# Nine chained adjacency products: sharing every loaded block between neighbouring products, with first layers folded into the products before

**Profile.** How to read it: one execution, slowest core, us unless ns; L and a number is a source line. 1 busy time by engine, 2 the same in 40 slices (tenths; PEclk the granted TensorE clock), 3 DMA queues, 4 the chain that set the end, 5 groups by cost and what they waited for, 6 DMA issues and landing times.

```text
span 1842.7 us, 21091 instructions
## 1 busy us (share of the span) xinstructions
PE 1795.8 (97%) x7584; PEld 1364.4 (74%) x7584; DVE 1438.7 (78%) x1439; ACT 1120.7 (61%) x1227; POOL 0.2 (0%) x4
## 2 busy tenths in 40 slices
PE   7999999999999999999999999999999999999997
PEld 3444457777788888777788788777878887887775
DVE  5999989898865655898776556998867657888887
ACT  6777766767655543666664445666654546666664
POOL 0000000000000000000000000000000000000000
PEclk9999999999999999999999999999999999999999
DMA  8888888888976665888877556888776657999995
GB/s 331 277 289 277 286 294 326 323 328 323 343 295 231 226 221 203 301 324 294 323 261 264 207 204 231 324 305 324 271 270 215 228 204 257 347 359 349 352 347 203
DMA packets 79184, 522.18 MB, mean 283 GB/s; under 512 B 9088, under 2 KB 15104, under 8 KB 16128
## 3 DMA queue, kind: packets, MB, share of 16 engines
q1 hardware_dynamic: 74880, 519.02, 78.1%
q10 hardware_dynamic: 4224, 2.10, 0.4%
HBM read 518.98 MB, written 2.10 MB: 283 GB/s over the span
## 4 chain that ended last, share of the span: by engine, by line
PE 71%; DVE 13%; DMA 6%; issue 5%; ACT 4%; DVEq 0%; ACTq 0%; SPq 0%
PE ps_main L673 14%; PE ps_main L674 14%; PE ps_main L675 14%; PE ps_main L690 10%; DVE a_lo L476 7%; PE ps_part L674 4%; PE ps_part L673 4%; PE ps_part L675 4%; ACT a_hi L377 4%; DMA raw<-in_a 3%; DMA raw<-in_at 3%; PE ps_rows L714 3%; PE ps_hid L735 2%; PE ps_hid L740 2%; DVE rows_out L612 1%
## 5 line engine op out<-in xcount | busy, mean ns | idle before, releaser
L476 DVE TENSOR_TENSOR a_lo<-raw,a_hi 128x2048 fp32r<-128x2048 f32 x428 | 974.8, 2290 | 262.9 <-ACT a_hi L377 257.7
L377 ACT CAST a_hi<-raw 128x2048 fp32r<-128x2048 f32 x428 | 813.3, 1909 | 250.3 <-PE ps_part L675 91.1
L673 PE MATMUL ps_main<-a_hi,x_hi 128*128 128x512 f32 x1712 | 711.2, 415 | 23.5 <-DVE a_lo L476 20.6
L674 PE MATMUL ps_main<-a_lo,x_hi 128*128 128x512 f32 x1712 | 669.3, 391 | 0.0
L675 PE MATMUL ps_main<-a_hi,x_lo 128*128 128x512 f32 x1712 | 669.3, 391 | 0.0
L673 PEld LDWEIGHTS ps_main<-a_hi,x_hi 128*128 128x128 f32 x1712 | 322.2, 188 | 124.8 <-DVE a_lo L476 30.6
L674 PEld LDWEIGHTS ps_main<-a_lo,x_hi 128*128 128x128 f32 x1712 | 322.5, 188 | 80.2 <-issue 18.7
L675 PEld LDWEIGHTS ps_main<-a_hi,x_lo 128*128 128x128 f32 x1712 | 322.0, 188 | 69.1
L690 PE MATMUL ps_main<-raw,x_in 128*128 128x512 f32 x512 | 226.5, 601 | 11.4 <-DMA raw<-in_at 11.4
L690 PEld LDWEIGHTS ps_main<-raw,x_in 128*128 128x128 f32 x512 | 97.3, 193 | 129.2 <-issue 116.9
L370 ACT ACTIVATE junk<-raw 128x512 bf16<-128x512 f32 x256 | 157.7, 617 | 43.4 <-DMA raw<-in_at 42.9
(11 more groups left out here) (89 smaller groups left out, 842.4 us busy)
## 6 DMA issues: line engine op xcount, KB each, us to landing
raw<-in_at SPq DMA_DIRECT2D x428, 1024.0 KB, 5.0
raw<-in_a SPq DMA_DIRECT2D x64, 1024.0 KB, 6.9
x_in<-in_x SPq DMA_DIRECT2D x8, 256.0 KB, 8.1
out<-rows_out ACTq DMA_DIRECT2D x8, 256.0 KB, 4.8
w_uv_W<-in_uv_W SPq DMA_DIRECT2D x3, 64.0 KB, 9.7
w_vu_W<-in_vu_W SPq DMA_DIRECT2D x3, 64.0 KB, 6.8
w_W_t<-in_W_t SPq DMA_DIRECT2D x1, 64.0 KB, 11.7
w_W_self<-in_W_self SPq DMA_DIRECT2D x1, 64.0 KB, 11.5
```

The costliest lines, as they stand in the source:

```text
L377: nc.scalar.copy(a_hi[:, place(slot, n, HALF), :], loaded).then_inc(act_groups, 1)
L476: nc.vector.tensor_tensor(a_lo[:, k, :], loaded, a_hi[:, k, :].bitcast(F32), ALU.subtract).then_inc(dve_groups, 1)
L673: nc.tensor.matmul(bank[:, :], tile(hi, jt), block_hi, start=first and j == 0, stop=False)
L674: nc.tensor.matmul(bank[:, :], tile(hi, jt), block_lo, start=False, stop=False)
```

**Starting point.**

| what | value |
|---|---|
| median of three runs | 1843.02 us (1839.47 to 1848.36) |
| span of the profiled execution | 1842.7 us |
| TensorE busy | 1795.8 us, 97% |
| VectorE busy | 1438.7 us, 78% |
| ScalarE busy | 1120.7 us, 61% |
| HBM read | 518.98 MB, 283 GB/s over the span |
| granted TensorE clock | 9 tenths or more in all 40 slices |
| shares of the chain of waits | PE 71%, DVE 13%, DMA 6%, issue 5%, ACT 4% |

**Reference program.**

```python
x = layernorm(x + relu(inv_deg * (a*adj + (1-a)*I) @ x @ W.T + b))                 # product 0
x = layernorm(x + x @ W_self + (adj @ x / deg) @ W_neigh)                          # product 1
u = x
for _ in range(3):                                                                 # products 2 to 6
    v = mlp_uv(adj @ u)      # three 128x128 layers, leaky_relu after each
    u = mlp_vu(adj @ v)      # the third u isn't used
x = layernorm(x + v)
x = layernorm(x + (adj / rowsum) @ x @ W_in + (adj.T / colsum) @ x @ W_out)        # products 7 and 8
```

**Patch.** A *visit* is one load of a block, a *turn* one use of it by one product. All neighbours among products 0 to 7 now share blocks: even products walk the chunks upwards, odd ones downwards, and each visit whose group is already new gives a second turn to the next product, one visit later (`LAG = 1`). Loads fall from 492 to 380; the turns stay at 576. In product 0 the 28 shared visits are split, and their first turn too uses the split form. The first layer of MLPs after the first is applied at the end of the MLP before (`W1` instead of a result in node space, `lin3` in its place). Transposed `x` comes from DRAM and isn't made on TensorE in product 0; `Prelu` on ScalarE takes the place of a bias on ScalarE and a maximum on VectorE. There are three raw buffers and five split ones (four of the five in product 0). All loops are unrolled.

```diff
-RING = 4
-HALF = 4
+RING = 3
+HALF = 5
+LAG = 1
...
+def groups_of(p, row):
+    if p == 0:
+        return list(range(row, NG)) + list(range(row))
+    if p == NPROD - 1:
+        return list(range(NG))
+    if p == NPROD - 2:
+        return list(range(row, NG))
+    return [row] + (list(range(row)) if p % 2 == 0 else list(range(NG - 1, row, -1)))
+
+def rows_of(p):
+    return list(range(NCH)) if p % 2 == 0 or p == NPROD - 2 else list(range(NCH - 1, -1, -1))
+
+def serves_next(p, row, g):
+    return p < NPROD - 2 and (g < row if p % 2 == 0 else g > row)
+
+def plan():
+    visits, turns = [], []
+    for p in range(NPROD):
+        late = []
+        for row in rows_of(p):
+            groups = groups_of(p, row)
+            shared = [g for g in groups if serves_next(p, row, g)]
+            for g in groups:
+                v = len(visits)
+                visits.append(Visit(v, p, row, g, p > 0 or g < row))
+                turns.append(Turn(v, p, row, g, False, g == groups[0], g == groups[-1]))
+                if g in shared:
+                    late.append(Turn(v, p + 1, row, g, True, g == shared[0], g == shared[-1]))
+                if late and late[0].v <= v - LAG:
+                    turns.append(late.pop(0))
+        turns += late
+    return visits, turns
...
+PE_STEPS = {
+    DIFF: dict(deg=1, rows=1),
+    MEAN: dict(turn=0, rows=1, own=2),
+    MLP_IN: dict(lin1=1, lin2=2, lin3=3, rows=4),
+    MLP: dict(lin2=2, lin3=3, rows=4),
+    MLP_NORM: dict(lin2=2, rows=3),
+    INMSG: dict(rows=1),
+    OUTMSG: dict(rows=1),
 }
...
+            for vis in VISITS:                                    # SyncE
+                v = vis.v
+                if v >= RING:
+                    before = VISITS[v - RING]
+                    if before.split:
+                        sp.wait_ge(lo_done, SPLITS[before.v] + 1)
+                    else:
+                        sp.wait_ge(acc_step, before.v + 1)
+                        sp.wait_ge(act_groups, before.v + 1)
+                        sp.wait_ge(pe_turns, GONE[before.v])
...
+                if vis.p == 0:                                    # VectorE
+                    wait_landed(dve, v)
+                    if i == 0:
...
+                    else:
+                        dve.wait_ge(acc_step, v)
+                        nc.vector.tensor_tensor(acc[:, :], acc[:, :], loaded, ALU.add).then_inc(acc_step, 1)
+                if vis.split:
+                    dve.wait_ge(act_groups, v + 1)
+                    nc.vector.tensor_tensor(a_lo[:, SLOT[v], :], loaded, a_hi[:, SLOT[v], :].bitcast(F32),
+                                            ALU.subtract).then_inc(lo_done, 1)
...
+                if u in NEEDS:                                    # TensorE, ahead of turn u
+                    if t.q:
+                        pe.wait_ge(x_done, ORDER[min(t.q, NPROD - 2) - 1, t.g] + 1)
...
+                product = split_product if vis.split else whole_product
+                for j in range(GJ):
+                    last = product(bank, t, j)
+                    if j == 1:
+                        for done, step in steps.get(2 * u + 1, []):
+                            epilogue(done, step)
+                last.then_inc(pe_turns, 1)
+                for done, step in steps.get(2 * u + 2, []):
+                    epilogue(done, step)
```

More of the change, by code:

```diff
@@ L52 @@
 NPROD = 9
[L55 to L66, removed]
-}
@@ L68 @@
[L68 to L106, removed]
@@ L109, in chunks @@
[L109 to L129, removed]
@@ L132, in slot_before @@
[L132 to L157, removed]
+DIFF, MEAN, MLP_IN, MLP, MLP_NORM, INMSG, OUTMSG = range(7)
@@ new lines @@
+KIND = [DIFF, MEAN, MLP_IN, MLP, MLP, MLP, MLP_NORM, INMSG, OUTMSG]
+LN_KINDS = (DIFF, MEAN, MLP_NORM, OUTMSG)
+MLP_KINDS = (MLP_IN, MLP, MLP_NORM)
+HIDDEN_KINDS = (MLP_IN, MLP)
+Visit = namedtuple("Visit", "v p row g split")
+Turn = namedtuple("Turn", "v q row g part first final")
+def groups_of(p, row):
[6 more added lines that the diff above has]
+    return [row] + (list(range(row)) if p % 2 == 0 else list(range(NG - 1, row, -1)))
@@ new lines @@
+VISITS, TURNS = plan()
+NV, NT = len(VISITS), len(TURNS)
+GONE = [0] * NV
+for _u, _t in enumerate(TURNS):
+    GONE[_t.v] = _u + 1
+NEEDS = {}
+for _u, _t in enumerate(TURNS):
+    NEEDS.setdefault((min(_t.q, NPROD - 2), _t.g, _t.q == 0 and VISITS[_t.v].split), _u)
+NEEDS = {u: k for k, u in NEEDS.items()}
+ENDS = [(t.q, t.row) for t in TURNS if not t.part and t.final]
+END_TURN = {(t.q, t.row): u + 1 for u, t in enumerate(TURNS) if not t.part and t.final}
+ORDER = {pr: e for e, pr in enumerate(ENDS)}
@@ new lines, with split_slots @@
+STARTS = {(t.q, t.row): u for u, t in reversed(list(enumerate(TURNS))) if not t.part and t.first}
+PARTS = [(t.q, t.row) for t in TURNS if t.part and t.final]
+PART_TURN = {(t.q, t.row): u + 1 for u, t in enumerate(TURNS) if t.part and t.final}
+PART_ORDER = {pr: j for j, pr in enumerate(PARTS)}
+def split_slots():
+    slot, earlier, holder, n = {}, {}, {}, 0
+    n0 = sum(w.split for w in VISITS if w.p == 0)
+    for w in VISITS:
+        if not w.split:
+            continue
+        s = n % (HALF - 1) if w.p == 0 else (n - n0) % HALF
+        slot[w.v], earlier[w.v] = s, holder.get(s)
+        holder[s], n = w.v, n + 1
+    return slot, earlier
@@ new lines, with visit_ticks @@
+SLOT, EARLIER = split_slots()
+SPLITS = {v: i for i, v in enumerate(SLOT)}
+def visit_ticks():
+    ticks = []
+    for w in VISITS:
+        if w.split:
+            t = 2 * GONE[EARLIER[w.v]] if EARLIER[w.v] is not None else 0
+        else:
+            t = 0
+        if w.v >= RING:
+            b = VISITS[w.v - RING]
+            t = max(t, ticks[b.v] if b.split else 2 * GONE[b.v])
+        ticks.append(max([t] + ticks[-1:]))
+    return ticks
+TICK = visit_ticks()
+VISITS_AT = {}
+for _w in VISITS:
+    VISITS_AT.setdefault(TICK[_w.v], []).append(_w)
@@ new lines, with steps_by_tick @@
+DVE_STEPS = {
+    DIFF: dict(mix=0, degree=1, sums=1, norm=3, lo=3),
+    MEAN: dict(agg=0, sums=1, norm=3, lo=3),
+    MLP_IN: dict(agg=0, lo=4),
+    MLP: dict(agg=0, lo=4),
+    MLP_NORM: dict(agg=0, sums=3, norm=4, lo=4),
+    INMSG: dict(agg=0, sums=1),
+    OUTMSG: dict(agg=0, sums=1, norm=3),
+}
+def steps_by_tick(table):
+    out = {}
+    for e, (p, row) in enumerate(ENDS):
+        for name, after in table[KIND[p]].items():
+            out.setdefault(2 * END_TURN[p, row] + after, []).append((e, name))
+    return out
@@ L158, in adj_resnorm, with count @@
+TICKS = range(2 * NT + 12)
+def count(kinds, e):
+    return sum(KIND[p] in kinds for p, _ in ENDS[:e])
+def adj_resnorm(nc, x, xt, at_blocks, a_blocks, mats, rows, cols, alpha, ident_d, out):
     with ExitStack() as ctx:
@@ L184, in adj_resnorm @@
[L184 to L190, removed]
+        x_hi = [sb(f"x_hi{i}", [P, JT * P], F32R) for i in range(2)]
+        x_lo = [sb(f"x_lo{i}", [P, JT * P], F32R) for i in range(2)]
+        partial = sb("partial", [P, NCH, CH])
+        agg, h1, h2, h3 = (sb(k, [P, CH]) for k in ("agg", "h1", "h2", "h3"))
@@ L263, in adj_resnorm @@
         prep = sem("prep")
-        stored = sem("stored")
+        stored = [sem(f"stored{i}") for i in range(2)]
+        n_const = 16 * (1 + len(mats) + len(cols) + len(rows) + 1)
         def source(p):
-            return [None, 0, 1, 0, 1, 0, 1, 0, 0][p]
+            return 1 if p == NPROD - 1 else p % 2
         def target(p):
[L272 to L281, removed]
@@ L300, in place, with chunk_tile @@
[L300 to L317, removed]
-            if p in FOLLOWS:
-                eng.wait_ge(agg_added, NCH * FOLLOWS[p] + k + 1)
-            else:
-                eng.wait_ge(agg_copied, NCH * (p - sum(f < p for f in FOLLOWS)) + k + 1)
+        def chunk_tile(t, row, q):
+            return tile(t, QT * row + q)
@@ L323, in adj_resnorm, with per_row, tag, wait_landed @@
+        def per_row(t, row, q):
+            return t[:, QT * row + q:QT * row + q + 1]
+        def tag(p):
+            return "uv" if p % 2 == 0 else "vu"
+        def wait_landed(eng, v):
+            eng.wait_ge(raw_in[v % RING], 16 * (v // RING + 1))
+        def wait_rows_free(eng, e):
+            if e and KIND[ENDS[e - 1][0]] in HIDDEN_KINDS:
+                eng.wait_ge(x_done, e)
+            elif e:
+                eng.wait_ge(rows_read, e - count(HIDDEN_KINDS, e))
         block = ctx.enter_context(nc.Block())
@@ L354, in adj_resnorm @@
-        n_const = 16 * (1 + len(mats) + len(cols) + len(rows) + 1)
+            for vis in VISITS:
[8 more added lines that the diff above has]
+                        sp.wait_ge(pe_turns, GONE[before.v])
+                if v < NG:
+                    sp.dma_start(chunk(x_res, v), chunk(x, v)).then_inc(x_landed[v], 16)
+                blocks = a_blocks if vis.p == NPROD - 1 else at_blocks
+                sp.dma_start(raw[:, v % RING, :], blocks[vis.row, vis.g]).then_inc(raw_in[v % RING], 16)
```

(209 more changed lines are left out.)

549 lines of the change are left out of this document (163 added, 386 removed).

**Effect.** Change in run time: +8.5%.

The changed kernel takes 2001.62 us (median of four runs, 1997.57 to 2003.08) and the kernel before 1844.62 us: a ratio of 1.085, 95% interval 1.0825 to 1.0876, or 157 us more. (The kernel before has a fourth run here, so its median differs a little from the table's.) The change reads 403.57 MB in place of 518.98 MB, so the loads went as planned, and still it lost.

What follows compares the result with a forecast made beforehand. TensorE was taken to set the time nearly everywhere. Gains of 23, 7 and 8 us (38 us) against losses of 8, 18 and 8 us (34 us) left 4 us less: 1839 us, between 1808 and 1872.

Steps and rivals of the forecast that it cites:

- A split turn takes 2.72 us, and 576 turns remain: All products: twelve matmuls of a split turn take TensorE 2.72 us when nothing holds it; the 576 turns stay.
- Product 8 keeps its 64 loads, so 8 us for the lost buffer: Product 8, mainly: three raw buffers leave each block less time for transfer, cast and subtraction, 8 us more.
- The small layers cost only their matmuls: Row epilogues: folding first layers moves matmuls and removes none; no time was put on waits ahead of small layers.
- The saved loads lie mostly off the path: All products: the 112 saved loads, with casts and subtractions, mostly don't set the time, as TensorE does nearly everywhere.
- The idle time of product 1 goes, 8 us: Product 1: TensorE's idle time of 8 us there disappears, a gain of 8 us.
- VectorE in product 0 has 5% less room than TensorE's two turns give: 8 us: Product 0: 28 visits get a 2.29 us subtraction on top of a 2.29 us accumulation on VectorE, 8 us more.
- a gain of 30 us from cheaper turns and lost transposes: Product 0: 28 turns go from whole to split, 23 us less; transposes go, some 7 us less.
- Six starts of a product, 3 us each, 18 us: Product starts: six begin with the chunk just finished, two late turns covering its epilogue; 3 us each, 18 us more.
- The strongest way to the other side, 1869 us: Product 8's loop costs 20 us instead of 8, six starts 6 us each: 1869 us; chance of slower 0.36.

**Why the prediction was wrong.**

It forecast 1839 us from the work that TensorE has to do, and put 34 us on everything that might make it wait. The measured time is 2001.6 us.

**The main cause of the slowdown** is the order and the slack of the work between rows, not the amount of work. The changed kernel puts the small layers of a finished row (the matmuls of its epilogue with 128x128 weights) half a turn behind its end in TensorE's queue, while the row's aggregate, which they need, stands on VectorE behind the splits of three or four later blocks. With three raw buffers those splits wait for transfers that haven't landed. TensorE waited 115 us ahead of small layers, against 4.5 us in the kernel before. Bounding the line to two blocks gave 62 us back (the small layers' waits fell to 42 us), moving the steps of products 0, 1, 7 and 8 later 52 us, a fourth raw buffer 33 us, and the three together 145 of the 157 us lost (1856.6 us, small layers' waits 14 us). The split visits of product 0, the folded first layers, the steps with `Prelu` and the unrolled loops are all still in that kernel, so what they cost beyond what they save is at most the last 14 us. ScalarE's stand at the normalisation's standard deviation (`std`), with casts behind it, is not shown to be a cause: it waited there 205 us in the changed kernel and still 184 us with the three together. The Trainium skill says in "PSUM — Partial Sum Buffer", section "Engine vs sequencer instructions", that the queues of ScalarE and VectorE are strict FIFO; the trace agrees, with `agg` starting 2.2 us after the second of two subtractions that stand ahead of it and `std` keeping casts back for 4.72 us.

Step by step:

- *A split turn takes 2.72 us, and 576 turns remain*: right, 2.72 us in the new trace too, but as the time of a kernel it holds only while TensorE always has something to do. Product 3 came near it (201.4 us for 64 turns, which are 174 us without epilogues; TensorE busy for 197.5 us), products 0 and 8 didn't.
- *Product 8 keeps its 64 loads, so 8 us for the lost buffer*: the term that failed most plainly. Product 8 took 238.8 us and not 196.7, 42 us more, since the change replaced not its loads but the order of its epilogue and its buffers; TensorE's waits ahead of small layers there came to 42 us. In product 8 the fourth buffer alone brought 20 us back, later steps alone 25, the bound alone nothing and the three together 45. To the whole changed kernel the fourth buffer alone is worth 33 us; taking it from the kernel before (with its loops unrolled) cost that one 70 us.
- *The small layers cost only their matmuls* ("Folding the first layers moves matmuls and removes none" is what the prediction says of them; of the epilogues it priced only the starts of products): the step that failed first, since nothing was put on it. The prediction looked at no step number and no queue, although `rows=1` stood in the diff, and so had no term for the 115 us that TensorE waited ahead of them, the largest wait of all.
- *The saved loads lie mostly off the path*: borne out. With the bound, the later steps and the fourth buffer together, and still 112 loads fewer than before, the nine products took 1826.7 us from the first matmul to the last, as before the change (1826.4 us).
- *The idle time of product 1 goes, 8 us*: wrong. Product 1 took 220.1 us and not 209.4, and TensorE idled there for 19 us.
- *VectorE in product 0 has 5% less room than TensorE's two turns give: 8 us*: the reading is loose, as an accumulation and a subtraction are 4.58 us, 16% less than the two turns' 5.44 us. Product 0 lost 36 us at equal work (the 28 turns that moved into it priced at 2.72 us each), where the forecast had a gain of 30 us from cheaper turns and lost transposes and a loss of these 8, a miss of 58 us. What the lost transposes gave wasn't measured by itself. Cutting 58 us of VectorE's summing there gave only 18 us back; the three changes of order and buffers gave 44 us (358.4 to 314.7).
- *Six starts of a product, 3 us each, 18 us*: right in total, and partly luck: no row stood behind the 3 us. TensorE waited 18.9 us in six waits for a new `x`, the longest 6.6 us.
- *The strongest way to the other side, 1869 us*: right in direction, and much too small, as it had the buffers and not the queues.
- *The start of the kernel*: no term. The first matmul came 12 us later, at 18.8 us and not at 7.1.

Idle time may also have cost twice. In the profile the mean granted clock fell from 0.996 to 0.963 (core, span, clock of the two kernels):

```profile
core 0: 1842.7 us, clock 0.996
```

```profile
core 0: 2000.7 us, clock 0.963
```

The records show two levels, full and half (2.4 and 1.2 GHz), so 2 x 0.037 x 2000.7 = 148 us ran at half speed, against 2 x 0.004 x 1842.7 = 15 us before. At most half of the difference, 67 us, is time that full speed would have saved; how much of that set the end wasn't measured by itself. The low stretches stand in products 0, 1, 6, 7 and 8, where TensorE idled, and one reaches from the end of product 1 into product 2; none stands in products 3 to 5. One of them, in product 8, began while TensorE idled for 5.86 us ahead of a small layer (stretch, its length, busy time of PE, PEld, DVE, ACT, POOL with counts, granted clock, DMA share, GB/s):

```profile
1872.90:1879.70 6.80, 4.47 (x15) 3.92 (x16) 6.70 (x15) 1.90 (x1) 0.00 (x0) 0.50 0.94 346
```

The Trainium skill, "TensorE: Matmul & The Clock Gate", Part 1, says that the clock falls to half after idleness; the trace agrees, with small layers of 2.04 us behind 5.86 us of idleness that take 1.05 us in the kernel before.

Of the last 14 us the start is 12: with the three together the first matmul still comes at 18.7 us and not at 7.1, behind TensorE's wait for all the small constants, which the kernel before put ahead of the second row; from there to the last matmul the kernel takes as long as before. No run moved the constants. Within these equal sums some time is still lost, and made up elsewhere: products 2 to 6 take 17 us more at equal work, with two waits for a hidden layer at the start of product 6 of 10 us together; that wasn't taken apart. Nor was it tried whether the bound and the later steps would do without the fourth buffer.

**What to carry to other kernels.**

When a change makes the main engine's work the whole forecast, check for each step that this engine takes in between where its input stands in the other engine's queue: how many items are ahead of it, and what those wait for. A deeper look-ahead on one in-order engine delays what another needs soon, so look-ahead, step distance and buffers have to be set together; here each gave back part, and all three together nearly everything (no two of them were tried without the third). Count a stall on TensorE at more than its length, since the matmuls behind it may run at the lower clock.

**What was not expected of the hardware.**

- TensorE's busy time is no measure of its work: it rose from 1795.8 to 1821.3 us although 28 of its turns got cheaper, since slow matmuls count as busy (a matmul of `ps_part` from `a_hi` and `x_hi` took 414 ns in the mean, and 389 before). The Trainium skill, "Perfetto Trace Analysis", section "Identifying the Most-Contended Engine", warns that matmul busy time doesn't show the distance from full speed; the trace agrees.
- A transfer of 1 MB took 4.9 us from issue to landing in product 8 of the changed kernel, and 6.9 us in the kernel before (medians; the first line is the changed kernel's):

```profile
raw<-in_a SPq DMA_DIRECT2D x64, 1024.0 KB, 4.9
raw<-in_a SPq DMA_DIRECT2D x64, 1024.0 KB, 6.9
```

  So landing became quicker while the rate fell from 352 to 264 GB/s. As an estimate from these numbers, rate times landing, 1.3 MB were under way and not 2.4 MB: a short time to landing went with fewer transfers in flight.
